# Stage boundaries of a graph transformer block: last stores waited for by their reader, adjacency and weights through GpSimd's queue, first key weights loaded one stage earlier

**Profile.** One profiled execution on the slowest core, in us unless ns is written; L12 is line 12 of the kernel. 1 busy time (PEld: TensorE's weight loads), 2 busy tenths in 40 slices (PEclk: granted clock), 3 DMA queues, 4 the chain that ended last, 5 costly groups with the idle time before them and its releaser, 6 DMA issues. The chain is left out here.

```text
span 1551.3 us, 25223 instructions
## 1 busy us (share of the span) xinstructions
PE 1433.2 (92%) x9784; PEld 1356.1 (87%) x9784; DVE 741.4 (48%) x1513; ACT 604.1 (39%) x1333; POOL 303.1 (20%) x338
## 2 busy tenths in 40 slices
PE   6959899999999699999999999888999999799975
PEld 5759899999999699999999999788999999677753
DVE  7647432222321357756766766612222222366766
ACT  3348512121321256766766766511111111124434
POOL 2001000000000155466456456210000000000012
PEclk9989999999999799999999999999999999899998
DMA  9231252232322512112113103685212113543302
GB/s 232 41 82 35 91 178 88 77 99 75 108 76 87 158 24 71 47 52 84 39 47 84 44 28 116 216 194 137 69 51 71 46 52 115 167 119 96 104 27 93
DMA packets 145340, 140.40 MB, mean 91 GB/s; under 512 B 41143, under 2 KB 134223, under 8 KB 144855
## 3 DMA queue, kind: packets, MB, share of 16 engines
q1 hardware_dynamic: 142052, 128.15, 29.1%
q0 software_dynamic: 3184, 10.84, 2.4%
HBM read 94.77 MB, written 44.19 MB: 90 GB/s over the span
## 5 line engine op out<-in xcount | busy, mean ns | idle before, releaser
L1255 ACT ACTIVATE att_feat<-att_ps_z,att_neg_max 125x256 f32<-125x256 f32 x320 | 131.9, 479 | 117.0 <-DVE att_neg_max L1376 68.0
L1376 DVE TENSOR_REDUCE att_neg_max<-att_ps_z 125x2 f32<-125x512 f32 x160 | 103.2, 682 | 57.1 <-PE att_ps_z L1499 56.3
L1203 POOL TENSOR_TENSOR att_k_lo<-att_feat,att_k_hi 125x512 fp32r<-125x512 f32 x80 | 107.8, 1368 | 3.2
L1836 PE MATMUL sage_ps_a<-late_p,late_adj 125*125 125x256 f32 x400 | 98.0, 284 | 2.5 <-DMA late_adj<-adj_dram 2.5
L1838 PE MATMUL sage_ps_a<-late_p,late_adj 125*125 125x256 f32 x400 | 97.7, 283 | 0.0
L132 PE MATMUL sage_ps_p<-graph_wide_hi,turned_hi 128*125 128x256 f32 x320 | 91.0, 284 | 6.3 <-PEq L92 4.8
L132 PE MATMUL sage_ps_s<-late_ws_hi,turned_hi 128*125 128x256 f32 x320 | 91.1, 285 | 4.0 <-DVE sage_mid L1797 4.0
L133 PE MATMUL sage_ps_s<-late_ws_lo,turned_hi 128*125 128x256 f32 x320 | 90.8, 284 | 0.0
L134 PE MATMUL sage_ps_s<-late_ws_hi,turned_lo 128*125 128x256 f32 x320 | 90.7, 283 | 0.0
L133 PE MATMUL sage_ps_p<-graph_wide_lo,turned_hi 128*125 128x256 f32 x320 | 90.6, 283 | 0.0
L134 PE MATMUL sage_ps_p<-graph_wide_hi,turned_lo 128*125 128x256 f32 x320 | 90.5, 283 | 0.0
(11 more groups left out here) (315 smaller groups left out, 4531.5 us busy)
## 6 DMA issues: line engine op xcount, KB each, us to landing
sage_raw_f<-in_L_ffn_w SPq DMA_DIRECT2D x16, 512.0 KB, 4.0
adj_dram<-graph_adj SPq DMA_DIRECT2D x1, 5468.8 KB
late_adj<-adj_dram SPq DMA_DIRECT2D x5, 1093.8 KB
att_raw_v<-v SPq DMA_DIRECT2D x8, 625.0 KB
oT_hi<-att_att_hi SPq DMA_DIRECT2D x40, 125.0 KB, 1.7
oT_lo<-att_att_lo SPq DMA_DIRECT2D x40, 125.0 KB, 1.9
sage_x_in<-in_x SPq DMA_DIRECT2D x40, 125.0 KB
mid<-sage_mid SPq DMA_DIRECT2D x40, 125.0 KB
```

The costliest lines, as they stand in the source:

```text
L1203: nc.gpsimd.tensor_tensor(k_lo[0:M, t % 2, :], feat[0:M, t % 2, :], k_hi[0:M, t % 2, :].bitcast(F32), ALU.subtract).then_inc(k_ready, 1)
L1255: last = nc.scalar.activation(feat[0:M, t % 2, h * NF:(h + 1) * NF], ps_z[t % 2][0:M, h * NF:(h + 1) * NF], ACT.Exp, bias=neg_max[0:M, t % ...
L1376: nc.vector.tensor_reduce(neg_max[0:M, t % 2, :], ps_z[t % 2][0:M, :].rearrange("p (h f) -> p h f", h=2), AX_X, ALU.max, negate=True).then ...
L1836: pe.matmul(ps_a[t % 2][0:M, 0:PW], adj[0:M, t // 2, a, of(t)], p_hi[a], start=(a == 0), stop=False)
```

**Timings so far.**

| quantity | value |
|---|---|
| time, median of 3 runs | 1554.89 us (1547.45 to 1556.5) |
| the profiled execution | 1553.17 us, span 1551.3 us |
| TensorE matmul busy | 1433.2 us, 92% of the span |
| VectorE, ScalarE, GpSimd busy | 741.4, 604.1, 303.1 us |
| mean granted TensorE clock | 0.971 |
| TensorE idle before sage1's first product with the adjacency | 2.5 us, ended by the load of the adjacency |
| SyncE's wait for the last store of `mid`, end of sage1 | 2.2 us |
| SyncE's waits for the last stores of `hT`, end of sage0 | 2.0 us in 2 waits |
| DMA share in 980 to 990, 990 to 1000, 1000 to 1010 us | 0.95, 0.17, 0.16 |

**Reference program.**

```python
xn = layernorm(x)                                   # x: 1250 nodes x 1024
h  = relu(sage(xn, W_self0, W_neigh0, b0))          # sage: h @ W_self + mean over edges @ W_neigh + b
gnn = sage(h, W_self1, W_neigh1, b1)                # 20000 edges
q, k, v = split(xn @ w_qkv)                         # 16 heads of 64
q1, k1 = exp(q @ proj - max), exp(k @ proj - max)   # 256 features a head
att = (q1 @ (k1.T @ v)) / (q1 @ sum(k1) + 1e-6)
x = x + gnn + att @ w_out + b_out
n = layernorm(x)
x = x + bit_linear(silu(conv1d(bit_linear(n, w1))), w2)   # 8-bit activations, ternary weights
```

**Patch.** Semaphores of the last stores of `v`, `hT` and `mid` are handed to a later stage, and the stage that loads the data waits for them there. The two loads in the middle of nodes (the last panel of the value weights and the first of sage0's) move from SyncE to GpSimd. The first key weights of the attention are loaded in sage0 into the buffer of the ternary weights. The loads of the adjacency for sage1 move from SyncE in sage1 to GpSimd at the end of the attention, between its split of `wn_hi` and its last five splits of the output. In the tail the loads of `w1T` and `w2T` wait for that of `raw3`, ScalarE's second split no longer waits for VectorE's first, and the square root of a tile's variance is a step of its own, for the last tile ahead of `keep`, with one VectorE addition moved into the wait for it. Only the passing of arguments between stages is left out here.

```diff
...
         return self.sems[-1]
+    def hand_over(self, sems):
+        self.sems = [s for s in self.sems if not any(s is h for h in sems)]
+        return sems
+    def take(self, sems):
+        self.sems.extend(sems)
+        return sems
 def spread_dma(engine, to, what, sem):
...
             sp.dma_start(src_i[0:M, :], rows(edges_dram[1, 0:E])).then_inc(src_in, 16)
-            sp.wait_ge(v_done, NT)
-            for i, (at, w) in ((2, (slice(0, PW), panel(w_v, 3, PW))),
-                               (3, (slice(PW, HALF), panel(w_next, 0, PW)))):
-                sp.dma_start(wide_raw[:, :, at], w).then_inc(wv_in[i], 16)
             sp.wait_ge(src_in, 16)
-            for i in range(2):
-                sp.wait_ge(v_out[i], 16 * UNITS // 2)
         @block.gpsimd
...
                 pool.dma_start(v_dram[tile(t), at], v_kept_at[0:M, u % 2, 0:at.stop - at.start]).then_inc(v_out[u % 2], 16)
+                if u == NT - 1:
+                    pool.wait_ge(v_done, NT)
+                    for i, (at, w) in ((2, (slice(0, PW), panel(w_v, 3, PW))),
+                                       (3, (slice(PW, HALF), panel(w_next, 0, PW)))):
+                        pool.dma_start(wide_raw[:, :, at], w).then_inc(wv_in[i], 16)
         @block.vector
...
                         pe.sem_inc(all_done, 1)
+        return m.hand_over(v_out)
 def stage_sage0(nc, space, w_neigh, w_self, bias, ffn_w1T, ffn_w2T, xT_hi, xT_lo, adj, adj_dram, wide, inv_col,
-                ident, ones_r, unit_w, hT_hi_dram, hT_lo_dram, w1T_dram, w2T_dram):
+                ident, ones_r, unit_w, hT_hi_dram, hT_lo_dram, w1T_dram, w2T_dram, w_next):
...
         raw_f = space.sb("raw_f", [P, D], F32)
+        next_raw = space.over("next_raw", "raw_f", [P, KC, P], F32)
         tern = space.sb("tern", [P, D], BF16)
...
         h_out = [m.sem(f"h_out{t}") for t in range(CT)]
+        next_in = m.sem("next_in")
         f_in = m.sem("f_in")
...
                     load_ws(f + 2)
+                if f == NF_PAN - 1:
+                    sp.wait_ge(f_seen, 2 * f + 2)
+                    sp.dma_start(next_raw[:, :, :], panel(w_next, 0)).then_inc(next_in, 16)
                 for t in range(CT):
...
             sp.wait_ge(tern_out, 16 * 8)
-            for t in range(CT):
-                sp.wait_ge(h_out[t], 32 * NF_PAN)
         @block.scalar
...
                     turn_degrees()
+        return m.hand_over(h_out), m.hand_over([next_in])[0], next_raw
 HEADS, HD, NF = 16, 64, 256
...
         ps_o = m.psum("ps_o", [P, BANK])
+        m.take(v_out)
+        m.take(h_out)
+        m.take([k_first_in])
+        adj_in = [m.sem(f"adj_in{i}") for i in range(PAIRS)]
         raw_in = {n: m.sem(f"raw_{n}_in") for n in "qkvp"}
...
                              ).then_inc(raw_in["v"], 16)
-            load_w("k", 0)
             load_w("q", 0)
             load_p(0)
+            for i in range(2):
+                sp.wait_ge(v_out[i], 16 * 3 * NT // 2)
             load_v(0)
-            sp.wait_ge(w_ready["k"], 1)
             load_w("k", 1)
...
                     for c in range(CT):
+                        sp.wait_ge(h_out[c], 32 * KC)
+                    for c in range(CT):
                         sp.wait_ge(g_done["q"], hp * CT + (c + 1))
...
             def split_w(n, hp):
-                pool.wait_ge(raw_in[n], hp * 16 + 16)
+                pool.wait_ge(raw_in[n], hp * 16 + (16 if n == "q" else 0))
                 nc.gpsimd.tensor_copy(w_hi[n][:, :, :], raw[n][:, :, :]).then_inc(w_hi_ready[n], 1)
...
                     nc.gpsimd.tensor_copy(wn_hi[:, :, :], next_raw[:, :, :]).then_inc(wn_hi_ready, 1)
+                    pool.wait_ge(z_done, HP * 2 * NT)
+                    pool.wait_ge(kv_added, HP * NT + 2)
+                    pool.wait_ge(g_done["q"], HP * CT)
+                    for i in range(PAIRS):
+                        spread_dma(pool, adj[:, i, :, :].bitcast(F32), adj_dram[:, :, 2 * i * M:2 * (i + 1) * M], adj_in[i])
                 for s in (0, 1):
...
                             keep("k", hp + 1, KEEP[s])
-            for n in "kq":
-                act.wait_ge(raw_in[n], 16)
-                nc.scalar.copy(w_hi[n][:, :, :], raw[n][:, :, :]).then_inc(w_hi_ready[n], 1)
+            for n, there, what in (("k", k_first_in, k_first), ("q", raw_in["q"], raw["q"])):
+                act.wait_ge(there, 16)
+                nc.scalar.copy(w_hi[n][:, :, :], what[:, :, :]).then_inc(w_hi_ready[n], 1)
             split_p(0)
...
                 dve.wait_ge(w_hi_ready[n], hp + 1)
-                nc.vector.tensor_tensor(w_lo[n][:, :, :], raw[n][:, :, :], w_hi[n][:, :, :].bitcast(F32),
+                what = k_first if n == "k" and hp == 0 else raw[n]
+                nc.vector.tensor_tensor(w_lo[n][:, :, :], what[:, :, :], w_hi[n][:, :, :].bitcast(F32),
                                         ALU.subtract).then_inc(w_ready[n], 1)
...
                                for k in range(KC)]).then_inc(p_done, 1)
-def stage_sage1(nc, space, w_neigh, w_self, b_graph, b_out, x, w_out, hT_hi, hT_lo, adj_dram, inv_col, mid_dram, raw, w_hi, w_lo, adj,
-                p_parts, oT_hi_dram, oT_lo_dram, out_parts, out_raw, o_first):
+        return m.hand_over(adj_in)
+def stage_sage1(nc, space, w_neigh, w_self, b_graph, b_out, x, w_out, hT_hi, hT_lo, inv_col, mid_dram, raw, w_hi, w_lo, adj,
+                adj_in, p_parts, oT_hi_dram, oT_lo_dram, out_parts, out_raw, o_first):
...
         ps_s = [m.bank(f"ps_s{i}") for i in range(2)]
-        adj_in = [m.sem(f"adj_in{i}") for i in range(PAIRS)]
+        m.take(adj_in)
         raw_in = {n: m.sem(f"raw_{n}_in") for n in "ns"}
...
                                  ).then_inc(o_in, 16)
-            def load_adj(i):
-                spread_dma(sp, adj[:, i, :, :].bitcast(F32), adj_dram[:, :, 2 * i * M:2 * (i + 1) * M], adj_in[i])
             def load_base(t, j):
...
                 load_base(t, 0)
-            for i in range(3):
-                load_adj(i)
             def load_next(j):
...
                     load_w(n, j + 1)
-            def step(j, first=False, last=False):
+            def step(j, last=False):
                 if last:
...
                     sp.dma_start(out_raw[1][:, :, :], panel(w_out, 1, PW)).then_inc(out_in[1], 16)
-                elif not first:
+                else:
                     load_next(j)
                 for t in range(NT):
-                    if first and t in (1, 3):
-                        load_adj(3 + t // 2)
-                    if first and t == 4:
-                        load_next(j)
                     if last and t == 3:
...
                         load_base(t + 2 - NT, j + 1)
-            step(0, first=True)
-            with sp.Fori(1, NPAN - 1) as j:
+            with sp.Fori(0, NPAN - 1) as j:
                 step(j)
             step(NPAN - 1, last=True)
-            for i in range(2):
-                sp.wait_ge(mid_out[i], 16 * (NPAN * NT // 2 + 1))
             sp.wait_ge(o_in, 64)
...
                 step(j)
+        return m.hand_over(mid_out)
 GROUPS_T = tuple((t, t + 2) for t in range(0, NT, 2))
...
         ps_o = [m.bank(f"ps_o{i}") for i in range(2)]
+        m.take(mid_out)
         raw_in = m.sem("raw_in")
...
                 spread_dma(sp, x1[:, t, :], mid_dram[tile(t), :], m_in[t])
+            for i in range(2):
+                sp.wait_ge(mid_out[i], 16 * (D // PW * NT // 2 + 1))
             for t in range(3):
...
             pool.dma_start(raw3[:, :, :], panel(w_out, 3, PW)).then_inc(raw_in, 16)
+            pool.wait_ge(raw_in, 16)
             pool.dma_start(w1T[:, :, :], w1T_dram).then_inc(f_in, 16)
...
                 nc.scalar.activation(spare[:, 1:2], spare[:, 0:1], function)
-            def quant(t):
+            def root(t):
                 act.wait_ge(var_ready, t + 1)
                 nc.scalar.activation(norm_x[0:M, t, 3:4], norm_x[0:M, t, 2:3], ACT.Sqrt).then_inc(root_ready, 1)
+            def quant(t):
                 act.wait_ge(scaled, t + 1)
...
             act.wait_ge(raw_in, 16)
-            act.wait_ge(w_ready, 1)
             split_w(3, raw3[:, :, :])
+            root(0)
             quant(0)
             keep(0)
+            root(1)
             quant(1)
...
             keep(1)
+            root(2)
             quant(2)
...
                         keep_code(2 * g - 2)
-                    keep(t - 1)
+                    if t < LAST_T:
+                        keep(t - 1)
+                    root(t)
+                    if t == LAST_T:
+                        keep(t - 1)
                     quant(t)
...
                     keep(t - 1)
+                    root(t)
                     quant(t)
...
                 link(nc.vector.bn_stats(stats[0:M, t % 2, i, :], x1[0:M, t, columns(i)]))
-            def norm(t):
+            def norm(t, meanwhile=None):
                 r = lambda n: norm_x[0:M, t, n:n + 1]
...
```

(29 more changed lines are left out.)

**Predicted.** The prediction took TensorE, busy for 92% of the span, as the bound, with gains only at stage boundaries. It summed 6 + 1.5 + 2 + 4 + 2 + 3 - 5 = 13.5 us saved, giving 1541 us, range 1528 to 1556.

**Effect.**

| | before | changed |
|---|---|---|
| time, median of 4 runs | 1553.24 us | 1528.43 us |
| profiled execution, its span | 1553.17, 1551.3 us | 1523.75, 1521.3 us |
| TensorE matmul busy | 1433.2 us | 1427.1 us |
| first SyncE load of sage0 | 184.96 us | 166.44 us |
| first SyncE load of the attention | 518.44 us | 498.60 us |

The account below looks back on a forecast made before the run.

Parts of the forecast that it names:

- can only win: Whole kernel: with TensorE busy for 92% of the span, gains come only at boundaries between stages, where TensorE stands idle.
- The 1.5 us for the values' stores: End of nodes: no longer waiting there for the store of the values saves 1.5 us.
- The two other removed waits: Last hidden-layer stores before the attention, 2.0 us in two waits; store of the sum at sage1's end, 2 us.
- The first key weights: Start of the attention: weights already loaded save 4.4 us; with the wait for the hidden layer's stores, 6 us.
- The adjacency on GpSimd: End of the attention: ten issues ahead of the last five splits cost about 8 us on GpSimd; 5 us counted lost.
- the transfer itself fits: End of the attention: DMA engines nearly idle from 990 to 1010 us, so the adjacency's transfer fits there.
- 3 for the adjacency: Sage1: no longer waiting 2.5 us for the adjacency, and with its clock kept, saves 3 us.
- 2 for the stores at its end: End of sage1: no longer waiting for the store of the sum saves 2 us.
- The rival that would have made the kernel slower: End of the attention: issues block GpSimd until 5.6 MB drain, some 25 us; about 1560 us; slower by over 1%: 0.08.
- the weight load that no longer shares the engines: Tail: making two other weight loads wait behind the chain's 12.83 us load gives back some 4 us.
- the earlier root: Tail, last tile: taking the root earlier saves an estimated 2 us.

**Why the prediction was wrong.**

**The main cause of the measured outcome is the place of two weight loads in SyncE's list, which the prediction did not cost at all.** It forecast 13.5 us and no change beyond 1% as the likeliest case; the kernel gained 1.6%. For the end of nodes, the first stage, it counted 1.5 us, for stores of the values no longer waited for. The two loads that move in the middle of that stage had no term in its sum, although the trace of before shows SyncE in its window loads until 106.5 us, ScalarE waiting 16.23 us for those weights, and TensorE idle for 15.72 us. The sum was made from the boundaries alone, since TensorE "can only win" there; a wait of that size inside a stage was passed over, because the profile gave its end as "issue" and not as a load. Measured: sage0, the second stage, starts 18.5 us earlier. With these two loads alone on GpSimd, it started 16.5 us earlier and the old kernel took 0.9893 of its time; with them kept on SyncE but put ahead of its last fifteen window loads, 16.3 us earlier and 0.9880. The whole change took 0.9841. So two thirds to three quarters of the outcome come from the order of SyncE's list, and GpSimd's queue has no part in it.

**The 1.5 us for the values' stores are not there.** They go through GpSimd's queue, and from the last of them to the next stage it is 5.1 to 5.4 us in three runs with the wait and 5.25 us without it. The two other removed waits are for stores of SyncE and did give something: about 1.3 us at the end of sage0, and 2.1 us at the end of sage1, where TensorE's idle time was 5.2 or 5.3 us in every run with the wait and 3.1 us in every run without it. The prediction had 2 for each.

**The first key weights: right.** The prediction counted 6 us, with the store's wait at the end of sage0; TensorE's idle time at the start of the attention fell from 14.65 to 8.96 us, by 5.7, and the 1.3 us of that wait are among them.

**The adjacency on GpSimd: both terms too small, and the step "the transfer itself fits" was wrong.** The change has GpSimd load the adjacency, in five pairs of transfers, ahead of its last splits of the attention's output. The issues took 7.5 us, as estimated (8), and TensorE's wait for the delayed splits grew by 4.8 us, as counted (5). But the DMA engines' idle time was not free to use. The prediction saw 20 us of it and took the transfer for 5.6 MB; that is the five large transfers alone, with the five small ones it is 6.1 MB, and between 965 and 987 us the DMA engines moved 212 to 237 GB/s at full share. Each split of the output waits for the store of the one before, and two of those stores, behind the adjacency, kept their splits waiting 12.71 and 11.02 us instead of 1.04 and 1.60. The end of the attention, from the last projection of its keys to the start of sage1, took 71.2 us instead of 52.4, 18.7 more. With the adjacency put back to SyncE in sage1, and nothing else, it took 56.1 us. So 15.1 us of this are the adjacency's. The other 3.6 are not isolated; in that run the granted clock was 0.50 to 0.66 from 963 to 975 us (the lower level, 1.2 GHz, for most of it), while it stayed at 1.00 over the end of the attention before.

Sage1, the second graph layer, gave back 12.2 us, where the prediction had counted 3 for the adjacency and 2 for the stores at its end. There are 2.5 us for the adjacency and 2.1 for the stores. Another 4.0 us were once more a place in SyncE's list: the second panel of weights stood behind the adjacency there, was issued at 1054.19 us, 41 us into the stage, and ScalarE waited 8.41 us for it, VectorE's sums waited behind ScalarE's split, and TensorE stood idle for 4.0 us before the sums were made. This wait is gone in the changed kernel, and back (3.9 and 4.0 us) in the two runs where SyncE loads all or most of the adjacency again. TensorE's products themselves took 306.9 us in this stage instead of 310.6; in 57 us of it, from its 30th us on, the granted clock was 1.00 instead of 0.94.

With the adjacency put back to SyncE, the kernel took 0.9789 of the time of before rather than 0.9841: by the medians that part of the change is a loss, though the two intervals overlap a little. The Trainium skill, "DMA: Bandwidth & Descriptors", section "Issuing engines are not separate DMA queues", says that transfers started by any engine run on the same 16 DMA engines and interleave. The trace agrees: the late stores were SyncE's, the transfer beside them GpSimd's.

**The rival that would have made the kernel slower had the right place and the wrong mechanism.** It had GpSimd's issues of the adjacency block until the data drain, some 25 us. They did not; they took 0.9 and 0.6 us each. What does wait for the data is the end of the stage, which therefore does not end as soon as its engines have run their lists. With all five pairs issued behind the last splits, no engine worked from 992.6 us on and sage1 started at 1019.2 us, when the transfer was through; with one pair of five there, and the others on SyncE in sage1, it started at 990.6 us, and the kernel took 0.9751. The runs show neither which instruction of the stage's end holds nor whether a transfer of this size in SyncE's queue would hold it too.

**The tail: right in kind, under-sized.** The prediction counted 4 us for the weight load that no longer shares the engines and 2 for the earlier root; measured from the first product to the end it is 10.1 us in these two profiles. Over all the runs the old tail took 212.8 to 215.2 us and the new one 205.1 to 207.6, so some 8 us is the better figure. The load fell from 12.83 to 9.84 us, TensorE's waits ahead of its last dense products fell from 11.6 us to 6.8, and in the first 40 us the granted clock was 0.96 instead of 0.87. These parts were not run one by one.

**What looks right in the rest of the sum is luck.** Without nodes the prediction had counted 12.0 us, and the two profiles give 11.5. But the end of the attention lost 18.7 us where 5 were counted, and sage1 and the tail gave 22.3 where 11 were counted; these errors cancel.

**What to carry to other kernels.**

Ask of every moved load where it stood in its engine's list, and look for the wait that it ended inside the stage, also where the profile calls the releaser "issue"; an engine with a loop of small loads holds up whatever stands behind it. Idle DMA engines are not free when short stores in a chain of waits run beside the new transfer. In this kernel, a prefetch on GpSimd across a stage's end must be small enough to have landed before the other engines are done, or the stage waits for it.

**What the runs showed of the hardware.**

- The end of a stage, closed by a barrier of all engines, waited for transfers in GpSimd's queue that nothing in the stage waited for: TensorE stood idle for 28.2 us with 6.1 MB in flight, for 3.3 us with a fifth of it, and for 2.7 us with none. A last store of 125 KB from SyncE did not hold it so: in the changed kernel the tail's first product ran at 1316.2 us, while SyncE still waited until 1317.2 us for the last store of sage1.
- Fifty window loads of 4 KB, each with an address read into a register, kept SyncE for 91.8 us, 1.84 us apiece on average. Ten GpSimd issues for the 6.1 MB of the adjacency took 7.5 us in all, where in the kernel before SyncE's issues for the same pairs took 4.4 to 5.9 us for the second transfer of each of the first three.
- Stores of 125 KB that land in 1.7 and 1.9 us (medians of their two kinds in the kernel before, the longest of the second kind 4.5 us) took up to 13.0 us beside the adjacency.
